# Joining the parts of a streamed cross-attention inside the loop, with a running maximum

## The diff under test

Row 0 of `stepmax` now holds the maximum over all blocks so far, so that the maximum of a block is a running one. Each block's part is turned in the loop, one slot after the copy, back into the bank that it came from, and joined to the sum at once; ahead of that the sum is scaled by exp(old maximum - new maximum), the fade. The weighted values of the next block wait for the join, where they waited for the copy. One part buffer replaces 13, and the merging at the end goes. VectorE's copy of the turned maximum moves from the fourth slot to the third.

```diff
             def part_out(b):
                 act.wait_ge(S["pv_done"], 2 * last_step(b) + 2)
-                act.activation(parts[:, b, :], pv_bank[:, :], ACT.Copy).then_inc(S["part_ready"], 1)
+                if b >= 1:
+                    act.wait_ge(S["pe_partT"], b)
+                act.activation(part[:, :], pv_bank[:, :], ACT.Copy).then_inc(S["part_ready"], 1)
+
+            def fade_out(b):
+                act.wait_ge(S["fade_diff"], b)
+                if b >= 3:
+                    act.wait_ge(S["faded"], b - 2)
+                act.activation(fade[:, b % 2, :], fade[:, b % 2, :], ACT.Exp).then_inc(S["fade_ready"], 1)
...
+                    if q == 5:
+                        for b in range(1, NB):
+                            if t == last_step(b) + 1:
+                                fade_out(b)
...
                 if first and b > 0:
-                    pe.wait_ge(S["part_ready"], b)
+                    pe.wait_ge(S["joined"], b)
...
             def turn_part(b):
                 pe.wait_ge(S["part_ready"], b + 1)
...
                 for g in range(GROUPS):
-                    last = pe.matmul(B[b % 2][:, g * GH * VW:(g + 1) * GH * VW], parts[:, b, g * P:(g + 1) * P],
+                    last = pe.matmul(pv_bank[:, g * GH * VW:(g + 1) * GH * VW], part[:, g * P:(g + 1) * P],
                                      const[:, C_SEL:C_SEL + GH * VW], start=True, stop=True)
                 last.then_inc(S["pe_partT"], 1)
...
-                    if t > NS and q % 4 == 3 and 2 * (t - NS - 1) + q // 4 < NB - 3:
-                        turn_part(2 * (t - NS - 1) + q // 4)
-            for b in range(NB - 3, NB):
-                turn_part(b)
+                    if q == 3:
+                        for b in range(NB):
+                            if n - 1 == last_step(b):
+                                turn_part(b)
...
+            def fade_diff(b):
+                if b >= 3:
+                    dve.wait_ge(S["faded"], b - 2)
+                dve.tensor_tensor(fade[:, b % 2, :], stepmax[:, 0, :], curmax[:, :], ALU.subtract
+                                  ).then_inc(S["fade_diff"], 1)
+
+            def keep_running(b):
+                if b >= 1:
+                    dve.wait_ge(S["fade_diff"], b)
+                dve.tensor_scalar(stepmax[:, 0, :], curmax[:, :], 1.0, None, ALU.mult).then_inc(S["run_kept"], 1)
+
+            def fade_joined(b):
+                dve.wait_ge(S["fade_ready"], b)
+                dve.wait_ge(S["joined"], b)
+                dve.tensor_tensor(merged, merged, per_head(fade[:, b % 2, :], VW), ALU.mult).then_inc(S["faded"], 1)
+
+            def join(b):
+                dve.wait_ge(S["pe_partT"], b + 1)
+                turned_part = pv_bank[:, 0:H * VW].rearrange("p (h v) -> p h v", v=VW)
+                if b == 0:
+                    dve.tensor_copy(merged, turned_part).then_inc(S["joined"], 1)
+                else:
+                    dve.wait_ge(S["faded"], b)
+                    dve.tensor_tensor(merged, merged, turned_part, ALU.add).then_inc(S["joined"], 1)
...
-                    if q == 3:
+                    if q == 2:
                         for b in range(NB):
                             if t == last_step(b) + 1:
                                 max_turned(b)
+                    if q == 3:
+                        for b in range(NB - 1):
+                            if t == last_step(b) + 1:
+                                if b >= 1:
+                                    fade_diff(b)
+                                keep_running(b)
                     if q == 5 and t + 2 < NS:
                         keys_low(t + 2)
+                    if q == 4 and t == NS:
+                        fade_diff(NB - 1)
+                    if q == 6:
+                        for b in range(1, NB):
+                            if t - LAG == last_step(b):
+                                fade_joined(b)
+                    if q == 5:
+                        for b in range(NB):
+                            if t - LAG - 1 == last_step(b):
+                                join(b)
...
-            for b in range(NB):
-                dve.wait_ge(S["pe_partT"], b + 1)
-                bank = B[b % 2][:, 0:H * VW].rearrange("p (h v) -> p h v", v=VW)
-                ins = dve.tensor_tensor(merged if b == 0 else piece, bank, per_head(bmax[:, b, :], VW), ALU.mult)
-                ins.then_inc(S["dve_partT_read"], 1)
-                dve.wait_ge(S["dve_partT_read"], b + 1)
-                if b:
-                    link(dve.tensor_tensor(merged, merged, piece, ALU.add))
```

More of the change, by code:

```diff
@@ L74 @@
     "mparts_ready",
-    "bmax_ready",
+    "fade_diff",
+    "run_kept",
+    "fade_ready",
+    "faded",
+    "joined",
     "mt_done",
@@ L89 @@
     "dve_xn", "pe_xnT", "dve_xnT", "pe_q", "dve_qparts", "pe_qT", "dve_q0", "act_q0",
-    "dve_dmax", "act_bw", "pe_partT", "dve_partT_read",
+    "pe_partT", "dve_partT_read",
     "dve_att", "pe_attT", "dve_attT", "pe_xo",
@@ L121, in perceiver_layer @@
         ones = sb("ones", [P, 1])
-        bmax = sb("bmax", [P, NB, H])
+        fade = sb("fade", [P, 2, H])
         small = sb("small", [P, 512])
@@ L127, in perceiver_layer @@
         xnT = sb("xnT", [P, DC, P])
-        stepmax = sb("stepmax", [P, BS, H])
+        stepmax = sb("stepmax", [P, BS + 1, H])
         curmax = sb("curmax", [P, H])
@@ L162, in perceiver_layer @@
         kst = [place(f"kst{i}", [P, 2, 2 * SK], F32R) for i in range(2)]
-        parts = place("parts", [P, NB, GROUPS * P])
+        part = place("part", [P, GROUPS * P])
         parts_start = temps_start + 8 * D + 2 * 4096
@@ L414, in _ @@
                         last.then_inc(S["act_q0"], 1)
-                    if t == NS + 1 and q == 2:
-                        act.wait_ge(S["dve_dmax"], 1)
-                        act.activation(bmax[:, :, :], bmax[:, :, :], ACT.Exp).then_inc(S["act_bw"], 1)
+                    if q == 5:
+                        for b in range(1, NB):
+                            if t == last_step(b) + 1:
+                                fade_out(b)
             act.wait_ge(S["dve_a_neg"], 1)
@@ L894, in step_max @@
                 dve.wait_ge(S["mx_done"], 8 * n + p + 1)
-                dve.tensor_reduce(stepmax[:, n % BS, 2 * p:2 * p + 2],
+                dve.tensor_reduce(stepmax[:, 1 + n % BS, 2 * p:2 * p + 2],
                                   mx_bank[p % 2][:, :].rearrange("p (a k) -> p a k", a=2), AX_X, ALU.max
@@ L902, in block_max @@
                 count = last_step(b) + 1 - first_step(b)
-                dve.tensor_reduce(curmax[:, :], stepmax[:, 0:count, :].rearrange("p s h -> p h s"), AX_X, ALU.max
-                                  ).then_inc(S["curmax_ready"], 1)
+                if b >= 1:
+                    dve.wait_ge(S["run_kept"], b)
+                dve.tensor_reduce(curmax[:, :], stepmax[:, (0 if b else 1):1 + count, :].rearrange("p s h -> p h s"),
+                                  AX_X, ALU.max).then_inc(S["curmax_ready"], 1)
                 dve.wait_ge(S["curmax_ready"], b + 1)
@@ L912, in block_max @@
                                          ALU.mult, ALU.subtract).then_inc(S["mparts_ready"], 1)
-                dve.tensor_scalar(bmax[:, b, :], curmax[:, :], 1.0, None, ALU.mult).then_inc(S["bmax_ready"], 1)
+            def fade_diff(b):
[19 more added lines that the diff above has]
+                    dve.tensor_tensor(merged, merged, turned_part, ALU.add).then_inc(S["joined"], 1)
             def max_turned(b):
@@ L920, in max_turned @@
                 dve.tensor_copy(maxT[:, :], v_bank[0:32, 0:P]).then_inc(S["mt_read"], 1)
+            merged = merged_t[:, :].rearrange("p (h v) -> p h v", v=VW)
             dve.memset(pv_bank[:, :], 0.0).then_inc(S["dve_pvzero"], 1)
@@ L967, in _ @@
                                 max_turned(b)
+                    if q == 3:
+                        for b in range(NB - 1):
+                            if t == last_step(b) + 1:
+                                if b >= 1:
+                                    fade_diff(b)
+                                keep_running(b)
                     if q == 5 and t + 2 < NS:
                         keys_low(t + 2)
-            dve.wait_ge(S["ld_small"], 48)
[L973 to L980, removed]
-            for b in range(NB):
-                dve.wait_ge(S["pe_partT"], b + 1)
-                bank = B[b % 2][:, 0:H * VW].rearrange("p (h v) -> p h v", v=VW)
-                ins = dve.tensor_tensor(merged if b == 0 else piece, bank, per_head(bmax[:, b, :], VW), ALU.mult)
-                ins.then_inc(S["dve_partT_read"], 1)
-                dve.wait_ge(S["dve_partT_read"], b + 1)
-                if b:
-                    link(dve.tensor_tensor(merged, merged, piece, ALU.add))
+                    if q == 4 and t == NS:
[8 more added lines that the diff above has]
+                                join(b)
+            dve.wait_ge(S["ld_small"], 48)
```

(1 more changed line is left out.)

## What the kernel has to compute

```python
q = query_states @ Wq.T + bq                  # 128 x 256, from layernorm(x)
k = key_value_states @ Wk.T + bk              # 12544 x 256
v = key_value_states @ Wv.T + bv
scores = jnp.einsum('bhqd,bhkd->bhqk', q, k)  # q scaled by 1/4
attn = jax.nn.softmax(scores, axis=-1)
ctx = jnp.einsum('bhqk,bhkd->bhqd', attn, v)
x = x + ctx.reshape(B, SQ, HIDDEN) @ Wo.T + bo
```

## Baseline

| | before |
|---|---|
| median of 3 runs | 597.11 us (596.58 to 602.25) |
| profiled execution | 594.74 us, its span 593.0 us |
| PE (TensorE matmul) busy | 551.9 us, 93% of the span |
| DVE (VectorE) busy | 425.9 us, 72% |
| ACT (ScalarE) busy | 329.6 us, 56% |
| share of the chain of waits | PE 78%, DVE 9%, DMA 5%, ACT 2% |

### Its profile

The page is one execution under the profiler, slowest core; times in us unless marked ns, Lnnn a source line. Parts: engine busy times, 40 slices in busy tenths (PEclk is TensorE's granted clock), DMA queues, the critical chain, the costliest instruction groups (busy, mean ns, idle before and its releaser), DMA issues.

```text
span 593.0 us, 15782 instructions
## 1 busy us (share of the span) xinstructions
PE 551.9 (93%) x6473; PEld 506.9 (85%) x6473; DVE 425.9 (72%) x810; ACT 329.6 (56%) x629; POOL 91.4 (15%) x75
## 2 busy tenths in 40 slices
PE   4787999999999999999999999999998999968797
PEld 3776899999999999999999999999996888837686
DVE  5689787787787787777877877877775227875674
ACT  2311667666676576666666766666755750043563
POOL 7551110101101101101111011011000000006000
PEclk9889999999999999999999999999999999988899
DMA  5989887868768567678787776686576009930000
GB/s 188 141 142 144 144 177 111 127 115 120 120 113 126 107 119 128 114 111 126 119 118 119 119 116 117 114 129 99 73 111 178 3 3 369 373 108 1 2 0 9
DMA packets 44507, 70.46 MB, mean 119 GB/s; under 512 B 6772, under 2 KB 14868, under 8 KB 44308
## 3 DMA queue, kind: packets, MB, share of 16 engines
q1 hardware_dynamic: 44436, 69.47, 63.2%
HBM read 30.56 MB, written 0.13 MB: 52 GB/s over the span
## 4 chain that ended last, share of the span: by engine, by line
PE 78%; DVE 9%; DMA 5%; SPq 3%; issue 2%; ACT 2%; POOL 0%; DVEq 0%; ACTq 0%
PE bank L571 16%; PE bank L587 15%; PE bank L547 15%; PE bank L530 10%; PE bank L515 10%; DMA kT<-kst 4%; PE bank L781 3%; SPq L242 3%; PE bank L797 2%; DVE stepmax L895 2%; PE bank L595 1%; PE bank L607 1%; PE bank L500 1%; DVE kst L877 1%; PE bank L790 1%
## 5 line engine op out<-in xcount | busy, mean ns | idle before, releaser
L895 DVE TENSOR_REDUCE stepmax<-bank 128x2 f32<-128x512 f32 x392 | 263.3, 688 | 98.9 <-PE bank L547 80.6
L380 ACT ACTIVATE probs<-bank 128x512 f32<-128x512 f32 x392 | 227.9, 602 | 149.5 <-PE bank L571 148.2
L547 PE MATMUL bank<-kT,qM 128*128 128x256 f32 x784 | 165.9, 293 | 8.5 <-DMA kT<-kst 6.5
L571 PE MATMUL bank<-qmat,kT 128*128 128x256 f32 x784 | 162.6, 292 | 4.7 <-DMA kT<-kst 1.9
L571 PEld LDWEIGHTS bank<-qmat,kT 128*128 128x128 f32 x784 | 120.1, 191 | 17.9 <-issue 10.1
L547 PEld LDWEIGHTS bank<-kT,qM 128*128 128x128 f32 x784 | 122.4, 193 | 14.8 <-DMA kT<-kst 5.8
L312 POOL TENSOR_TENSOR cparts<-ctxT,cparts 128x512 fp32r<-128x512 f32 x49 | 62.6, 1278 | 342.3 <-ACT cparts L359 342.3
L515 PE MATMUL bank<-cparts,wk 128*128 128x256 f32 x588 | 104.7, 290 | 0.7 <-POOL cparts L312 0.7
L530 PE MATMUL bank<-wv,cparts 128*128 128x256 f32 x588 | 103.1, 286 | 1.7 <-DVE maxT L920 0.4
L587 PE MATMUL bank<-probs,val 128*17 128x128 f32 x3136 | 95.1, 273 | 0.0
L530 PEld LDWEIGHTS bank<-wv,cparts 128*128 128x128 f32 x588 | 84.5, 192 | 4.1 <-DVE maxT L920 3.9
(11 more groups left out here) (184 smaller groups left out, 308.0 us busy)
## 6 DMA issues: line engine op xcount, KB each, us to landing
kT<-kst SPq DMA_DIRECT2D x294, 128.0 KB, 4.4
ctxT<-in_ctxT SPq DMA_DIRECT2D x49, 256.0 KB, 5.4
w<-in_w SPq DMA_DIRECT2D x24, 512.0 KB, 9.8
bias<-in_biases SPq DMA_DIRECT2D x1, 1024.0 KB, 5.3
qmat<-maxT SPq DMA_DIRECT2D x26, 8.0 KB
const<-in_const SPq DMA_DIRECT2D x1, 262.0 KB, 4.1
w_xk<-in_w_xk SPq DMA_DIRECT2D x1, 256.0 KB, 2.9
w_xv<-in_w_xv SPq DMA_DIRECT2D x1, 256.0 KB, 3.7
```

The source lines that it names most:

```text
L380: act.activation(probs[k % PROBS][:, :, :], sc_bank[k % 3][:, :].rearrange("p (h q) -> p h q", q=P), ACT.Exp).then_inc(S["exp_ready"], 1)
L547: last = pe.matmul(mx_bank[p % 2][:, a * SK:(a + 1) * SK], qM[:, p, a, :], kT[:, n % RING, p, :], start=True, stop=True)
L571: last = pe.matmul(sc_bank[k % 3][:, i * 2 * P:(i + 1) * 2 * P], kT[:, n % RING, p, j * P:(j + 1) * P], qmat[b % 2][:, p, :, :], start=Tru ...
L895: dve.tensor_reduce(stepmax[:, n % BS, 2 * p:2 * p + 2], mx_bank[p % 2][:, :].rearrange("p (a k) -> p a k", a=2), AX_X, ALU.max).then_inc( ...
```

## On the chip

New time over old: 1.0087, so slower.

| | before | changed |
|---|---|---|
| median of 20 runs each | 596.14 us | 602.12 us |
| ratio, with its 95% interval | 1 | 1.0087 (1.0065 to 1.0109) |
| profiled execution, its span | 594.74, 593.0 us | 598.56, 596.7 us |

The kernel got slower by 0.87%, about 5.2 us (0.0087 x 596.14; 3.9 to 6.5 us, and the two medians differ by 6.0 us). No engine is busy for longer: of the page of the changed kernel, these lines are the busy time of the engines and the shares of the chain of waits.

A forecast was written before the change was run, and what follows sets the result against it. TensorE was taken to set the main loop's pace, busy 358.66 of 360 us. The terms +8.4 + 3 - 2.8 + 0.8 - 3.7 summed to +5.7 us, giving 602.8 us, range 598 to 607.

The forecast's parts named there:

- the ten steps with a turn: Main loop: ten turns moved in from the drain add about 10 x 0.84 = 8.4 us, with little waiting on top.
- the join falls into the time that the turn opens for it: Main loop, VectorE: the join, about 0.45 us per block, fits the time opened by the turn; no cost added.
- the fade, 0.3 us a block, 3 us: Loop step with the block's maximum, after the low keys: the fade holds TensorE up 0.3 us, +3 us over ten blocks.
- Three steps without turns: Drain: a bare step takes about 5.3 us, so three steps losing their two turns give back about 2.8 us.
- The step at the end of block 10: Drain: this step now waits for its copy and turn, +0.8 us by estimate.
- The tail behind the last weighted values: Kernel's end: a copy, one turn and one join, about 2.2 us, replace 5.9 us of turns and VectorE operations: -3.7 us.
- the way to the other side: Fades hide in VectorE's idle time, half of each turn in TensorE's waits: loop +4.2 against -5.7 us, kernel 595.6 us.

## Afterwards

### Why the time was forecast well, and which steps were wrong

The forecast was +5.7 us (602.8 us), the measured ratio gives +5.2 us. The main cause was forecast rightly, but two terms were wrong and one was missing, and they nearly cancelled: the ten steps with a turn cost 3.9 us more than forecast (12.25 against 8.4 us), and the ten with a block's maximum, forecast to cost 3 us, gave back 2.74 us. That the sum came out so close is luck.

In what follows, a step is the work on 256 keys, timed from the start of one step's weighted values to the start of the next; four steps make a block, and the drain begins where no keys are left to make.

**Main cause: ten turns of a part moved from the drain, where half of their time was hidden, into the loop, where TensorE is saturated.** Forecast: 10 x 0.84 = 8.4 us. Shown: with six of the eight matmul passes left out in blocks 0 to 9, and every wait kept, the steps that hold a turn fell from 10.15 to 9.49 us and the kernel from 1.0087 to 0.9989 of the time before. So a turn costs 0.89 us there, 8.9 us in all. In the drain two turns a step cost 6.24 - 5.45 = 0.79 us, 0.4 us each, since TensorE there waits for ScalarE's exponentials part of the time: 1.18 us in a step without turns, and 0.42 us in the same step with two. The Trainium skill, Perfetto Trace Analysis, § Identifying the Most-Contended Engine, says that TensorE's matmul busy share is not a good measure of how close a kernel is to its limit, and names the share of the weight loads as one to use instead. By both the loop is full here: in the kernel before the matmuls fill 358.66 and the loads 339.39 of 360 us (94%), and the passes taken out shortened the steps by their full time, so the trace doesn't part the two.

**Wrong: "the join falls into the time that the turn opens for it."** The turn does open 1.06 us of VectorE's time, but between the maxima of the fourth and the fifth of its eight slots; the join stood in the sixth, behind the low keys, where VectorE runs without a pause, and every maximum behind it came 0.43 us later. The kernel has two banks for the scores that these maxima are taken of, and TensorE's wait for one to be read grew to 0.44 us. Moving the join alone into the idle time took 0.34 us off each turning step (10.15 to 9.81 us), 3.4 us in all. So 0.89 + 0.34 makes up the 1.22 us by which the step grew. The Trainium skill, TensorE: Matmul & The Clock Gate, § Architectural detail: the array is 16× 32×32, not 1× 128×128, says that VectorE works strictly first in, first out. The trace agrees: in step 25 the scores of the next maximum were done at 250.19, but VectorE starts on it at 251.13 us, behind the join that it had begun at 250.78.

**Wrong: the fade, 0.3 us a block, 3 us.** It costs 0.10 us: the first step with a block's maximum, which has no fade, takes 9.04 us and those with it 9.14 us (9.41 and 9.53 us with VectorE's copy of the turned maximum back in the fourth slot). In all that is about 1 us in place of 3. Why so little was not tested by itself: the fade stands one maximum later than the join, nearer to the weighted values, during which VectorE gets no new maxima and can catch up.

**Missing: VectorE's copy of the turned maximum, one slot earlier.** The forecast gave this line no price. In the kernel before, TensorE waits 0.34 us for it in each of the ten steps with a block's maximum, since the maximum is turned in the bank of the values. That line alone, put into the kernel before, brings six of these steps from 9.42 to 9.03 us (the ten give 2.9 us, as three of the others wait for the maxima's DMA instead); taken out of the changed kernel, it brings them from 9.14 to 9.53 us. That is 0.39 us a block. It pays for the fades and leaves the ten steps 2.74 us shorter in sum (94.26 to 91.52 us; one of them lost 0.2 us again, with a wait for the maxima's DMA).

**The drain, right in mechanism.** Three steps without turns: forecast -2.8, measured -2.34 us (a bare step takes 5.45, not 5.3 us). The step at the end of block 10, whose turn now waits for the copy of its bank (0.83 us in the timeline): forecast +0.8, measured +1.20 us. The step at the end of block 11, where the same happens, was left out of the sum: +0.26 us. The tail behind the last weighted values: forecast 5.9 to 2.2 us, measured 5.9 to 2.3 us (only the turns, the copy and VectorE's operations on the parts; what follows to the kernel's end differs by some 1.5 us between executions).

Of the way to the other side, the fades hidden in VectorE's idle time nearly came; half of each turn hidden in waits that TensorE has anyway didn't: those waits are not in the loop but in the drain. Not looked into are the two steps in which the making of keys ends: one lost 0.28, the other gained 0.30 us.

### What to carry to other kernels

Ask where an engine has slack before moving its work, not whether the work "can overlap": here the same eight matmul passes cost 0.4 us in the drain and 0.89 us in a loop that TensorE fills, so a shorter tail (5.9 to 2.3 us) was paid for more than twice. Put a new operation of an in-order engine where that engine waits already, and look one slot further, at what queues behind it: 0.34 us a block hung on the slot alone. And price every line of a diff, the small reordering too: one moved copy was worth 2.9 us on its own in the kernel before, more than half of the whole difference; the changed kernel's loop takes 3.7 us more without it.

### What the runs showed of the hardware

The spread of the times goes with TensorE's granted clock. Of the 20 runs of the changed kernel, the three with a mean clock of 0.994 took 595.88 to 596.74 us, and the one with the lowest, 0.972, took the longest, 604.20 us. The six profiles (the kernel before, the changed one and four variants of them) show where the clock was low: from 67 to 460 us it was 1.00 in all of them, but ahead of that in one alone. They have nearly the same program up to the first weighted values, yet these start at 67.72 us where the clock over the first 67 us was 1.00, at 69.09 and 69.39 us where it was 0.95, at 69.88 us where it was 0.92, and at 70.65 and 71.73 us where it was 0.90. In windows from 15 to 45 us of the kernel before and of the changed kernel:

```profile
15.00:45.00 30.00, 23.30 (x158) 22.20 (x159) 22.83 (x40) 7.69 (x15) 16.21 (x11) 0.89 0.92 140
```

```profile
15.00:45.00 30.00, 21.70 (x163) 20.07 (x164) 23.13 (x41) 7.68 (x15) 17.01 (x11) 1.00 0.96 149
```

0.89 is a mean of stretches at 2.4 GHz and at 1.2 GHz (the reading is 0.50 from 24 to 26 us); 1.00 is 2.4 GHz throughout. In both cases TensorE had been busy for less than half of the 15 us before (6.65 and 6.95 us), so that doesn't tell them apart. In three of the other profiles the clock was 0.77 to 0.80 between 45 and 60 us.

Behind the loop it falls again. The four profiles of the changed kernel and its variants take 102.90 to 104.45 us from the start of the last weighted values to the end, the shortest with a clock of 0.96 from 500 to 590 us and the longest with 0.91. The two of the kernel before and its variant take 107.31 and 108.32 us at 0.92, where the changed kernel, at 0.92 too, takes 103.95 us; so the clock doesn't explain the gain there, nor the 1.0 us between the first two. What the lower level costs can be read directly: 64 passes of weighted values that take 1.94 us at 2.4 GHz took 3.60 us in the one step of the drain that ran almost wholly at 1.2 GHz (0.50 from 469 to 472 us, with VectorE's copy of the turned maximum put back). A difference of 5 us between two single executions therefore means nothing here, where one of 0.1 us between steps at the same clock does, if it recurs in every block.
